# Moving the gates of half 0 from the end of one phase to the start of the next, with both instruction orders drawn up anew

## The chip, the cores and the metric

The kernel runs on one core of one Trainium2 chip. The metric is the device time of one execution in microseconds (us), the median of three runs. A core has five instruction streams that matter here: TensorE (PE: matrix products; PEld is its weight load), VectorE (DVE), ScalarE (ACT), GpSimd (POOL, which issues the indirect gathers) and SyncE (SP, which issues the plain transfers). Each stream runs its instructions strictly in the order in which they were written and waits at semaphores for the others.

## The reference, cut to what matters

Four layers are applied to x (64 graphs of 128 nodes, 128 features, so 8192 nodes), each a graph part and a mixture-of-experts part, each added to x. The change touches the gates of layer 1's mixture. They come from an attention over 524,288 random edges of the flattened nodes:

```python
# _L1_ffn_ref, shortened; x_flat is 8192 x 128, four heads of four experts
h = (x_flat @ W_gat).reshape(M, HEADS, NUM_EXPERTS)
e = leaky_relu(a_src[src] + a_dst[dst], 0.2)            # per edge and head
ee = exp(e - segment_max(e, dst)[dst]); alpha = ee / segment_sum(ee, dst)[dst]
agg = segment_sum(h[src] * alpha, dst) + b_gat          # per node: 16 numbers
scores = layernorm(agg).reshape(.., HEADS, NUM_EXPERTS).mean(1)
w = softmax(top_k(scores, 2))                           # the gates of a node
out = sum over experts: gate * (gelu(x @ W1[e] + b1[e]) @ W2[e] + b2[e])
```

## The kernel before, in words

The nodes are 64 tiles of 128, handled as 16 groups of 4 tiles or 8 turns of 8 tiles. For the edge attention they form two halves of 32 tiles.

**Phase one** (`phase_a`) runs layers 0 and 1 up to the expert results of layer 1. Groups go through two at a time; beside them DVE sorts the edges by target. When the last group is out, three things are left. PE and ACT compute layer 1's experts for all groups: tasks `v1` and `v2`, whose results go to memory. POOL fetches, for pairs of tiles of half 0, the rows of the source nodes: tasks `rows` (function `pair_rows`, line 80, one indirect gather per slot of a tile), and the own rows of half 1 (task `own`, line 976). DVE folds each pair into running maximum, sum and denominator: task `edge` (the logits, lines 138 to 148), then `fall` (one Exp on ACT, line 1450), then `total` (the sums, lines 162 to 171). Row buffers exist four times in this phase, and `rows` of pair b waits for `total` of pair b-4. After the last `total` comes task `gates`: `further_sums` (a branch; it has work only where a node has more edges than slots), `settle_half` (lines 258 to 262) and `half_gates` (lines 2823 to 2844, with one Exp on ACT at line 1454). Task `begin` (lines 215 to 232) starts the sums of half 1 from the node's own row; it needs the own rows of half 1. Then all engines meet, and phase two's block starts.

**Phase two** (`phase_c`) needs the gates at once: task `load2` brings the expert results of a turn, task `sum` (line 2475) adds them to x, each times its gate; then `lift`, `climb`, `enter_end`, `adj`, `xt`, `agg`, `conv`, `settle` are layer 2's graph part, and `route`, `mark`, `list` decide which node goes to which expert. POOL fetches a pass's nodes (task `pull`, line 2160), PE transposes them and runs the experts in passes of 256 nodes (`flip`, `raise`, `lower`, line 2206), DVE takes the result (`take`, lines 2618 and 2622), POOL gathers the results back (`gather`). Layer 3 follows the same plan. Passes of layer 2's expert that all nodes share are put between the routed ones by the table `SHARED_AFTER`: entry t says after how many routed passes the shared passes of turn t come.

Beside this, phase two fetches the source rows of half 1 on POOL (`rows`, two buffers only, so pair b waits for pair b-2) and folds them on DVE (`edge`, here logits, Exp and sums in one piece). After the last one comes task `late`: the gates of half 1, the same code as `gates`. The sums of turns 4 to 7 need it.

**What sets the order.** Each phase has a list of tasks with their needs (`work_a`, `work_c`), a duration for each part of a task on its engine (`LONG_A`, `LONG`) and a landing time for transfers. `engine_orders` places the tasks in time with these figures. An engine that is free takes, of the tasks that are ready then, the one with the highest worth, so it is never left idle while something is ready. The worth is the longest path that follows the task, plus an offset for its kind from `PREFER_A` or `PREFER_C`: a pair (a, b), where task k of n gets a + b k / n. Kinds in `WHOLE` are placed in one piece. The result is a fixed sequence for each engine; what the chip then takes doesn't change it.

Of the kernel before, what the change touches and what calls it, by code (L numbers as in the profile page):

```python
# [12 lines left out]
P = 128  # L13
D = 128
NODES = 64 * P
NT = NODES // P
# [3 lines left out]
GROUPS = NT // GT  # L20
# [442 lines left out]
def sort_plan():  # L463
# [68 lines left out]
WHOLE = ("begin", "gates")  # L532
PREFER_A = {
    "adjT": (45.0, 63.0), "att": (9.0, 45.0), "begin": (-111.0, 44.0), "c1": (-41.0, 107.0), "c2": (-28.0, 18.0), "clear": (-52.0, -137.0),
    "comb": (-11.0, -36.0), "count": (-34.0, 30.0), "cv": (-45.0, -28.0), "dist": (130.0, -30.0), "edge": (60.0, 45.0), "encode": (41.0, -21.0),
    "ends": (-15.0, 31.0), "fall": (46.0, 56.0), "fetch": (116.0, -6.0), "fill": (35.0, 0.0), "first": (-22.0, -67.0), "fold": (66.0, 30.0),
    "gate1": (71.0, 0.0), "gate2": (-98.0, 93.0), "gate3": (51.0, 110.0), "gates": (-7.0, -74.0), "gb": (22.0, -49.0), "ghn": (7.0, 1.0),
    "gin": (93.0, 51.0), "gt": (18.0, -12.0), "hh": (37.0, 4.0), "index": (-35.0, 0.0), "keep": (-142.0, -36.0), "keys": (8.0, 0.0),
    "l0agg": (66.0, 79.0), "l0out": (32.0, -12.0), "last": (206.0, 29.0), "lg": (-90.0, -2.0), "lists": (-10.0, -13.0), "load": (65.0, 36.0),
    "loada": (-71.0, 44.0), "most": (-14.0, -2.0), "msg": (-22.0, -23.0), "nmp": (-35.0, 58.0), "nn": (122.0, 65.0), "norm0": (84.0, -53.0),  # L540
    "norm1": (-4.0, 142.0), "norm2": (5.0, -2.0), "norm3": (72.0, 2.0), "o": (40.0, 0.0), "ot": (-5.0, -25.0), "out": (-46.0, -9.0),
    "own": (-36.0, 11.0), "prepare": (0.0, -4.0), "r": (23.0, -15.0), "res": (2.0, 0.0), "rh": (27.0, 46.0), "rows": (20.0, 26.0),
# [7 lines left out]
def work_a():  # L550
# [15 lines left out]
        "l0out": lambda g: [("l0agg", g), ("prepare", 0)] + back("hh", g - 2),  # L566
# [15 lines left out]
        "gates": lambda k: [("total", AT_BATCHES - 1)],  # L582
# [11 lines left out]
        "c1": lambda g: [("xt2", g)],  # L594
        "se": lambda g: [("xt2", g), ("fold", 0)] + back("keep", g - 2),
# [39 lines left out]
    for h in range(HALVES):  # L635
# [4 lines left out]
                   "v1": CHUNKS1 * GROUPS, "v2": EXPERTS1 * GROUPS, "res": EXPERTS1 * GROUPS, "own": owns, "last": 1, "clear": 1, "begin": HALVES, "rows": AT_BATCHES * PIECES_OF_PAIR, "edge": AT_BATCHES, "fall": AT_BATCHES, "total": AT_BATCHES, "gates": 1, "xin": XINS})  # L640
# [156 lines left out]
def phase_a(nc, env, edge_index, weights):  # L797
# [10 lines left out]
    scalar_items = [(n, k) for n, k in orders[ACTE] if n not in ("begin", "fall", "gates")]  # L808
    vector_items = [(n, k) for n, k in orders[DVE] if n not in ("prepare", "fold", "encode", "sort", "index", "clear", "begin", "edge", "total", "gates")]
    pool_items = [(n, k) for n, k in orders[POOL] if n.startswith("stats")]  # L810

    with ExitStack() as ctx:
# [12 lines left out]
        gates_asked, gates_answered = sem("gates_diff_ready"), sem("gates_exp_ready")  # L825
# [13 lines left out]
        R, L, FX, O, G = env.first_edge_room, env.begin_room, env.kept_tiles, env.first_further_room, env.first_gate_room  # L839
# [116 lines left out]
        def _(pool):  # L956
# [22 lines left out]
            for what, k in orders[POOL]:  # L979
# [22 lines left out]
                elif what == "gates":  # L1002
                    further_gathers(pool, env, O, 0)
# [286 lines left out]
        def _(act):  # L1290
# [90 lines left out]
            for what, k in orders[ACTE]:  # L1381
# [66 lines left out]
                elif what == "fall":  # L1448
                    act.wait_ge(logits, asking["edge", k])
                    go(R.weights[k % 2], R.logits[k % 2], ACT.Exp).then_inc(weighed, 1)  # L1450
                elif what == "gates":
                    further_weights(nc, act, env, O, 0)
                    act.wait_ge(gates_asked, 1)
                    go(G.top.diff_exp[:, :], G.top.diff[:, :], ACT.Exp).then_inc(gates_answered, 1)

        @block.vector
        def _(dve):
# [180 lines left out]
            for what, k in orders[DVE]:  # L1638
# [43 lines left out]
                elif what == "total":  # L1682
                    edge_sums(nc, dve, env, R, k, 0, link, weighed, rows_used, weighing["fall", k])
                elif what == "gates":
# [158 lines left out]
def batch_of(turn, layer):  # L1843
# [4 lines left out]
    "rows": [(POOL, 7.5)], "edge": [(DVE, 3.9), (ACTE, 0.4), (DVE, 4.1)], "late": [(POOL, 0.3), (DVE, 19.0), (ACTE, 0.3), (DVE, 13.0)],  # L1848
# [13 lines left out]
WHOLE_C = ("edge", "late", "route")  # L1862
PREFER_C = {
    "adj": (-148.0, -240.0), "agg": (215.0, 35.0), "back": (-127.0, 39.0), "blend": (31.0, 14.0), "blend_end": (-147.0, -85.0),
    "climb": (-275.0, 275.0), "compare": (145.0, 292.0), "conv": (63.0, -144.0), "ease": (-21.0, 381.0), "ease_end": (-96.0, -219.0),
    "edge": (266.0, 132.0), "enter_end": (67.0, 320.0), "experts": (-211.0, -268.0), "f2_score": (-28.0, 249.0), "f2_xt": (-1.0, 129.0),
    "f3_score": (290.0, -218.0), "f3_xt": (49.0, -10.0), "fetch": (-47.0, 217.0), "flip": (-57.0, 66.0), "g3_xt": (105.0, 219.0),
    "gather": (-32.0, -138.0), "gather_last": (-185.0, -261.0), "late": (164.0, 322.0), "leave": (-53.0, 214.0), "lift": (-23.0, -44.0),
    "lift_end": (-149.0, -247.0), "list": (25.0, 127.0), "load2": (24.0, 5.0), "load3": (-494.0, 50.0), "lower": (-74.0, 47.0), "mark": (59.0, 99.0),
    "mask": (-113.0, -62.0), "mix": (306.0, -136.0), "project": (-33.0, 13.0), "pt": (358.0, 33.0), "pull": (94.0, 5.0), "raise": (206.0, 69.0),  # L1870
    "route": (-229.0, 78.0), "rows": (-460.0, -104.0), "save": (-510.0, -503.0), "settle": (184.0, 154.0), "settle_end": (-285.0, 46.0),
    "soften": (401.0, 180.0), "store": (-5.0, -440.0), "sum": (-336.0, 44.0), "take": (118.0, 26.0), "xt": (-12.0, 223.0)}
SHARED_AFTER = (0, 0, 6, 13, 19, 31, 40, 80)
# [21 lines left out]
def work_c():  # L1895
# [13 lines left out]
    needs = {  # L1909
# [1145 lines left out]
```

## Time and profile before

| | us |
|---|---|
| median of 3 runs | 2918.04 |
| lowest and highest run | 2912.92, 2920.19 |
| span of the profiled execution, first to last instruction | 2906.4 |
| median less span (what lies around the span, if the profiled execution is like the median) | 11.6 |

| engine | busy us | share of the span |
|---|---|---|
| PE | 2279.4 | 78% |
| PEld | 1686.0 | 58% |
| DVE | 1857.1 | 64% |
| ACT | 1379.7 | 47% |
| POOL | 1327.1 | 46% |

The profiled execution's own time outside the profiler is not given, so its span stands for it. The shares are averages over stretches with different limits; the rows further down split the span by stage. Phase two's first transfer is issued at 1528.8 us, which is taken as the border between the phases.

### The profile page before, as it was taken

How to read it: one execution, taken by the hardware profiler on the slowest of the kernel's cores; microseconds unless marked ns; L12 is line 12 of the kernel's file. 1: busy time of each engine (PE TensorE's matmuls, PEld its weight loads, DVE VectorE, ACT ScalarE, POOL GpSimd, SP SyncE). 2: the span in 40 equal slices, each digit the busy share in tenths (PEclk: the TensorE clock that was granted, in tenths of full speed). 3: DMA queues.
4: the chain of work that ended last, by engine and by line, in shares of the span. 5: the costliest groups of instructions: out<-in, count | busy, mean ns of one | idle time of the engine just before them, and what ended most of it. 6: DMA issues, size and time to landing. Idle time of an engine off the chain costs nothing. (4 is left out here: it accounts for less than half of the span.)

```text
span 2906.4 us, 41877 instructions
## 1 busy us (share of the span) xinstructions
PE 2279.4 (78%) x12152; PEld 1686.0 (58%) x12152; DVE 1857.1 (64%) x4712; ACT 1379.7 (47%) x3040; POOL 1327.1 (46%) x1219
## 2 busy tenths in 40 slices
PE   4888898989888879888821717579999998999990
PEld 3444444545545445555511616568888888888980
DVE  5988998776978847433367674377465476665312
ACT  3544556555646354455521506355646534444540
POOL 1020111010101066646765667723745747767776
PEclk9998999989898979899965758789999998998995
DMA  4010101000100111422213223233636536565762
GB/s 148 1 38 1 31 1 31 5 27 1 31 11 20 26 38 29 138 74 77 75 34 116 57 69 104 45 100 113 178 85 160 161 80 187 136 159 137 189 157 75
DMA packets 282475, 228.42 MB, mean 79 GB/s; under 512 B 90029, under 2 KB 234399, under 8 KB 281330
## 3 DMA queue, kind: packets, MB, share of 16 engines
q1 hardware_dynamic: 247442, 179.50, 21.1%
q0 software_dynamic: 34784, 46.03, 7.9%
q8 instruction: 104, 1.70, 0.2%
q14 instruction: 145, 1.19, 0.1%
HBM read 162.95 MB, written 63.70 MB: 78 GB/s over the span
## 5 line engine op out<-in xcount | busy, mean ns | idle before, releaser
L983 POOL TENSOR_TENSOR a_rstd<-a_var,minus_half 128x4 f32<-128x4 f32 x64 | 120.8, 1888 | 911.9 <-DVE a_var L1537 904.4
L1628 DVE TENSOR_TENSOR room<-room 128x1024 f32<-128x1024 f32 (+1 forms) x356 | 489.9, 1392 | 23.2 <-ACT room L1379 13.3
L2160 POOL DMA_INDIRECT c_slots<-sent,c_tokens_of_slots x340 | 354.9, 1044 | 197.1 <-PE bank L2331 100.6
L2425 ACT ACTIVATE weights_f<-bank,c_expert_b 128x256 f32<-128x256 f32 x680 | 276.8, 470 | 190.3 <-PE bank L2206 190.0
L2206 PE MATMUL bank<-c_experts_w,weights_f 128*128 x2720 | 345.2, 282 | 18.8 <-ACT weights_f L2425 11.6
L2206 PEld LDWEIGHTS bank<-c_experts_w,weights_f 128*128 128x128 f32 x2720 | 336.9, 198 | 30.6 <-issue 26.4
L2206 PE MATMUL bank<-c_slots_t,c_expert_w 128*128 128x256 f32 x1360 | 342.4, 397 | 12.2 <-ACT weights_f L2425 6.0
L2206 PEld LDWEIGHTS bank<-c_slots_t,c_expert_w 128*128 128x128 f32 x1360 | 255.6, 198 | 48.9 <-issue 16.7
L1013 PE MATMUL bank<-a_h1p,weights_a 128*128 128x512 f32 x544 | 249.8, 608 | 2.8 <-ACT a_dist_exp L1356 2.8
L2622 DVE TENSOR_TENSOR c_made<-bank,c_expert_b 128x256 f32<-128x256 f32 x170 | 72.1, 424 | 261.1 <-PE bank L2206 241.4
L80 POOL DMA_INDIRECT got_room<-table_dram,own_rows x184 | 191.5, 1041 | 75.4 <-issue 75.4
L80 POOL DMA_INDIRECT room<-table_dram,own_rows x178 | 180.0, 1011 | 94.5 <-issue 94.5
L1013 PE MATMUL bank<-a_xt,weights_a 128*128 128x512 f32 (+1 forms) x352 | 199.4, 661 | 19.0 <-DVE a_conv L1578 8.8
L1013 PEld LDWEIGHTS bank<-a_h1p,weights_a 128*128 128x128 f32 x544 | 102.9, 195 | 120.9 <-issue 114.9
L1013 PEld LDWEIGHTS bank<-weights_f,a_h 128*128 128x128 f32 x1024 | 128.2, 202 | 71.8 <-ACT a_h L1332 69.1
L1013 PE MATMUL bank<-weights_f,a_h 128*128 128x128 f32 x1024 | 137.2, 290 | 27.2 <-ACT a_h L1332 27.2
L2175 POOL DMA_INDIRECT got_room<-made,c_places x128 | 131.5, 1028 | 38.7 <-issue 36.6
L2175 POOL DMA_INDIRECT room<-made,c_places x128 | 129.7, 1013 | 38.9 <-issue 36.8
L1013 PE MATMUL bank<-spare_tiles,weights_f 128*128 128x512 f32 x256 | 129.1, 615 | 16.5 <-ACT a_h L1332 16.4
L2415 ACT ACTIVATE c_slots_t<-bank 128x256 f32<-128x256 f32 x170 | 65.5, 385 | 131.6 <-PE bank L2331 129.3
L1013 PEld LDWEIGHTS bank<-weights_a,a_h 128*128 128x128 f32 x768 | 98.3, 196 | 38.6 <-issue 17.9
L1013 PEld LDWEIGHTS bank<-a_xt,weights_a 128*128 128x128 f32 (+1 forms) x352 | 63.0, 199 | 97.6 <-issue 50.8
(529 smaller groups left out, 4563.7 us busy)
## 6 DMA issues: line engine op xcount, KB each, us to landing
c_expert_w<-in_weights_c SPq DMA_DIRECT2D x170, 256.0 KB
made<-c_made SPq DMA_DIRECT2D x170, 128.0 KB
results_dram<-a_results SPq DMA_DIRECT2D x64, 256.0 KB
room<-results_dram SPq DMA_DIRECT2D x16, 1024.0 KB, 7.4
c_expert_b<-in_f_b SPq DMA_DIRECT2D x170, 64.0 KB
room<-in_adj SPq DMA_DIRECT2D x32, 256.0 KB
sent<-c_rows_to_send SPq DMA_DIRECT2D x32, 256.0 KB, 3.8
c_slots<-sent,c_tokens_of_slots POOLq DMA_INDIRECT x340
```

The lines of the kernel that those rows point to most:

```text
L80: pool.indirect_dma_start(out=dst, out_offset=None, in_=env.rows_dram, in_offset=bass.IndirectOffsetOnAxis(ap=index, axis=0), bounds_check ...
L983: rstd.did(g_.tensor_tensor(st.rstd[:, :], st.var[:, :], env.minus_half[:, 0:GT], ALU.pow), what, k)
L1013: return nc.tensor.matmul(out, lhsT=lhsT, rhs=rhs, start=start, stop=stop, skip_group_check=True)
L1628: v.tensor_tensor((dv[:, :, 0, :], other(dv))[j], sv[:, :, 0, :], other(sv), (ALU.min, ALU.max)[j]).then_inc(sort_step, 1)
L2160: pool.indirect_dma_start(out=XS[p.r % S_BUFS][:, j, :], out_offset=None, in_=env.sent_dram[p.q], in_offset=bass.IndirectOffsetOnAxis(ap=T ...
L2175: pool.indirect_dma_start(out=rooms[turn % 2][:, c, t, :], out_offset=None, in_=env.made_dram[q], in_offset=bass.IndirectOffsetOnAxis(ap=P ...
L2206: return nc.tensor.matmul(out, lhsT=lhsT, rhs=rhs, start=start, stop=stop, skip_group_check=True)
L2415: go(XST[p.r % 2][:, :], XB[:, 0:SLOT], ACT.Copy).then_inc(flip_copied, 1)
L2425: go(H[p.m % 2][:, c, :], U[c // 2][:, (c % 2) * SLOT:(c % 2 + 1) * SLOT], func, bias=bias).then_inc(hidden, 1)
L2622: ins = v.tensor_tensor(YB[p.r % Y_BUFS][:, :, :], y, bcast(B2[p.r % W_BUFS][:, :], [P, SLOT_TILES, D], 1), ALU.add)
```

## The change

Task `gates` leaves phase one. Phase two gets a task `early`, which needs nothing and does the same for half 0 as `late` does for half 1; every `sum` now needs `early`, and so does `late`. The buffers of `early` lie in a part of `room` that phase two doesn't load into at its start, and in the own rows of half 0. Three groups of tasks get one more order constraint (`l0out`, `c1`, `se`: group 1 after group 0). All offsets of both phases and four of the eight entries of `SHARED_AFTER` have other values.

```diff
-    "gates": [(POOL, 0.5), (DVE, 20.0), (ACTE, 0.3), (DVE, 13.0)], "most": [(POOL, 2.0)],
+    "most": [(POOL, 2.0)],
...
-        "gates": lambda k: [("total", AT_BATCHES - 1)],
...
-        "l0out": lambda g: [("l0agg", g), ("prepare", 0)] + back("hh", g - 2),
+        "l0out": lambda g: [("l0agg", g), ("prepare", 0)] + back("hh", g - 2) + back("l0out", min(g, 1) - 1),
...
-                elif what == "gates":
-                    further_sums(nc, dve, env, O, 0)
-                    settle_half(nc, env, link, 0)
-                    half_gates(nc, dve, env, link, G, env.first_pick, env.first_picked, 0, gates_asked, gates_answered)
...
-WHOLE_C = ("edge", "late", "route")
+WHOLE_C = ("edge", "early", "late", "route")
...
-SHARED_AFTER = (0, 0, 6, 13, 19, 31, 40, 80)
+SHARED_AFTER = (0, 0, 6, 7, 21, 31, 36, 88)
...
+        "early": lambda k: [],
...
-        "late": lambda k: [("edge", AT_BATCHES - 1)],
-        "sum": lambda k: [("load2", k // EXPERTS1)] + before("sum", k - 1) + ([("late", 0)] if k // EXPERTS1 * PAIR >= HALF else []),
+        "late": lambda k: [("edge", AT_BATCHES - 1), ("early", 0)],
+        "sum": lambda k: [("load2", k // EXPERTS1)] + before("sum", k - 1) + [("early", 0)] + ([("late", 0)] if k // EXPERTS1 * PAIR >= HALF else []),
...
+        early, late = (0, env.early_further_room, env.early_gate_room, *env.early_picks), (1, env.further_room, G, PICK, PICKED)
...
-                        sp.wait_ge(late_gates, 1)
+                        sp.wait_ge(gates_ready, 2)
...
-                elif what == "late":
-                    further_sums(nc, dve, env, env.further_room, 1)
-                    settle_half(nc, env, link, 1)
-                    half_gates(nc, dve, env, link, G, PICK, PICKED, 1, late_asked, late_answered)
-                    dve.sem_inc(late_gates, 1)
+                elif what in ("early", "late"):
+                    half, room, gate, pick, picked = early if what == "early" else late
+                    further_sums(nc, dve, env, room, half)
+                    settle_half(nc, env, link, half)
+                    half_gates(nc, dve, env, link, gate, pick, picked, half, gates_asked, gates_answered)
+                    dve.sem_inc(gates_ready, 1)
...
+        early_room, early_rows = room[:, NT * P // 2:NT * P // 2 + 2 * quarter], env.own_rows[:, 0:HALF, :].rearrange("p t f -> p (t f)")
+        env.early_further_room = FurtherRoom(early_room)
```

Of the offsets, these are spoken of below (pairs a, b as above):

| kind | before | after |
|---|---|---|
| `fall` (phase one, ACT) | 46, 56 | 2316, 4713 |
| `v1` (phase one, PE and ACT) | -100, 43 | -6226, 4640 |
| `v2` (phase one, PE and ACT) | 112, -69 | 204, -1364 |
| `rows` (phase one, POOL) | 20, 26 | -113, 1826 |
| `own` (phase one, POOL) | -36, 11 | -3324, -1891 |
| `early` (phase two, DVE) | none | 2108, 900 |
| `edge` (phase two, DVE) | 266, 132 | -1531, 1434 |
| `sum` (phase two, DVE) | -336, 44 | -2284, -802 |
| `rows` (phase two, POOL) | -460, -104 | -521, 212 |
| `pull` (phase two, POOL) | 94, 5 | -200, -1808 |

## Rows read from the trace of the kernel before

**Rows 1.** busy (instructions) by stage: PE, PEld, DVE, ACT, POOL, PEclk, DMA share, GB/s.

```profile
0.00:1040.00 1040.00, 861.65 (x3435) 494.87 (x3436) 845.88 (x1612) 533.43 (x1170) 122.79 (x80) 0.91 0.09 27
1040.00:1477.00 437.00, 375.48 (x1763) 242.05 (x1762) 201.47 (x591) 233.99 (x379) 293.31 (x281) 0.94 0.26 72
1477.00:1529.00 52.00, 0.00 (x0) 0.00 (x0) 43.08 (x91) 1.89 (x6) 31.16 (x30) 0.51 0.10 19
1529.00:1560.00 31.00, 2.23 (x8) 1.43 (x8) 20.17 (x76) 1.56 (x3) 14.53 (x13) 0.50 0.76 263
1560.00:1740.00 180.00, 69.21 (x417) 60.26 (x418) 129.70 (x384) 54.83 (x116) 120.86 (x114) 0.66 0.20 51
1740.00:1911.00 171.00, 103.40 (x610) 91.36 (x610) 86.84 (x250) 75.61 (x166) 118.05 (x111) 0.79 0.27 67
...
2100.00:2810.00 710.00, 670.07 (x4535) 614.45 (x4535) 387.76 (x1211) 356.01 (x901) 467.17 (x446) 0.95 0.57 146
2810.00:2907.00 97.00, 21.50 (x141) 19.36 (x139) 20.06 (x70) 9.39 (x23) 66.70 (x66) 0.62 0.37 94
```

**Rows 2.** timeline of DVE at the end of phase one.

```profile
1489.83 0.19 DVE L171 TENSOR_TENSOR att_acc<-att_acc,room 128x32 f32<-128x32 f32 x1
...
1492.11 0.23 DVE L258 TENSOR_SCALAR att_den<-att_den 128x128 f32<-128x128 f32 x1 [2.09 <-issue]
...
1522.13 0.29 DVE L215 TENSOR_TENSOR room<-own_rows 128x128 f32<-128x128 f32 x1
...
1527.62 0.69 DVE L232 TENSOR_TENSOR att_acc<-att_acc,room 128x512 f32<-128x512 f32 x1
```

**Rows 3.** timeline of POOL over the same stretch, into phase two.

```profile
1478.60 0.99 POOL L976 DMA_INDIRECT own_rows<-table_dram,node_id  x1 [0.30 <-issue]
...
1511.22 1.69 POOL L976 DMA_INDIRECT own_rows<-table_dram,node_id  x1 [0.30 <-issue]
...
1515.82 1.00 POOL L976 DMA_INDIRECT own_rows<-table_dram,node_id  x1 [0.30 <-issue]
...
1528.83 1.97 POOL L2180 MEMSET got_room<- 128x1104 f32 x2 [12.01 <-POOLq L812]
...
1557.63 2.97 POOL L2148 TENSOR_TENSOR c_rstd_lift<-c_var_lift,minus_half 128x16 f32<-128x16 f32 x1 [12.36 <-DVE c_var_lift L2451]
```

**Rows 4.** DMA issues, 1515 to 1520 us; last number: us from issue to landing.

```profile
own_rows<-table_dram,node_id POOLq DMA_INDIRECT x2, 2.4
```

**Rows 5.** own-row gathers on POOL, before 1491.6 us and after it.

```profile
L976 POOL DMA_INDIRECT own_rows<-table_dram,node_id x10 | 10.0, 999 | 3.0 <-issue 3.0
...
L976 POOL DMA_INDIRECT own_rows<-table_dram,node_id x18 | 20.0, 1111 | 5.5 <-issue 5.5
```

**Rows 6.** groups on POOL, 1204 to 1478.5 us.

```profile
L80 POOL DMA_INDIRECT room<-table_dram,own_rows x178 | 180.0, 1011 | 94.5 <-issue 94.5
```

**Rows 7.** waits, 1204 to 1478 us: total us, times, longest.

```profile
DVE room L162 <- ACT room L1450: 150.6, 15, 16.6
```

**Rows 8.** timeline of DVE at the start of phase two.

```profile
1538.02 8.87 DVE L2475 SCALAR_TENSOR_TENSOR x<-room,gates,x 128x128 f32<-128x128 f32 x32 [9.71 <-DMA room<-results_dram]
...
1546.92 0.19 DVE L138 TENSOR_SCALAR got_room<-own_rows 128x46 f32<-128x46 int32 x1
```

**Rows 9.** groups on POOL, 1529 to 1869 us.

```profile
L80 POOL DMA_INDIRECT got_room<-table_dram,own_rows x184 | 191.5, 1041 | 75.4 <-issue 75.4
L2160 POOL DMA_INDIRECT c_slots<-sent,c_tokens_of_slots x24 | 25.0, 1041 | 7.1 <-issue 7.1
```

**Rows 10.** timelines: first pull, last row, late gates.

```profile
1735.95 1.00 POOL L2160 DMA_INDIRECT c_slots<-sent,c_tokens_of_slots  x1 [0.30 <-issue]
...
1867.12 1.00 POOL L80 DMA_INDIRECT got_room<-table_dram,own_rows  x1 [0.30 <-issue]
...
1880.72 0.46 DVE L258 TENSOR_SCALAR att_den<-att_den 128x128 f32<-128x128 f32 x1 [2.06 <-issue]
...
1911.88 1.40 DVE L2475 SCALAR_TENSOR_TENSOR x<-room,gates,x 128x128 f32<-128x128 f32 x5
```

More of the change, by code:

```diff
@@ L528 @@
     "clear": [(DVE, 8.0)], "begin": [(DVE, 3.5), (ACTE, 0.7), (DVE, 3.5)], "rows": [(POOL, 8.5)], "edge": [(DVE, 3.2)], "fall": [(ACTE, 0.45)], "total": [(DVE, 4.6)], "xin": [(SP, 0.6)],
-    "gates": [(POOL, 0.5), (DVE, 20.0), (ACTE, 0.3), (DVE, 13.0)], "most": [(POOL, 2.0)],
+    "most": [(POOL, 2.0)],
     "v1": [(PE, 0.9), (ACTE, 0.65)], "v2": [(PE, 2.2), (ACTE, 0.65)], "res": [(SP, 0.6)], "own": [(POOL, 5.3)]}
 HOP = 0.15
-WHOLE = ("begin", "gates")
+WHOLE = ("begin",)
 PREFER_A = {
[L534 to L542, printed above, removed]
[4 rows of a table removed]
@@ new lines @@
+    "adjT": (-201.0, -1696.0), "att": (1414.0, 1683.0), "begin": (-3830.0, -503.0), "c1": (-1941.0, 2299.0), "c2": (-725.0, -876.0),
+    "clear": (1117.0, 3203.0), "comb": (3018.0, -114.0), "count": (2762.0, -65.0), "cv": (5282.0, 3913.0), "dist": (-2691.0, -620.0),
+    "edge": (-1173.0, -659.0), "encode": (1579.0, 961.0), "ends": (-1403.0, 488.0), "fall": (2316.0, 4713.0), "fetch": (-3685.0, 788.0),
+    "fill": (5199.0, -51.0), "first": (68.0, 1676.0), "fold": (2840.0, 1050.0), "gate1": (1045.0, -2255.0), "gate2": (-2574.0, -2026.0),
@@ L639, in work_a @@
                    "fill": len(fills), "index": len(INDEX), "count": FIRST_KEYS // FIRST_COLS, "sums": 1, "save": 1, "first": FIRSTS, "ends": HALVES, "lists": HALVES, "most": HALVES,
-                   "v1": CHUNKS1 * GROUPS, "v2": EXPERTS1 * GROUPS, "res": EXPERTS1 * GROUPS, "own": owns, "last": 1, "clear": 1, "begin": HALVES, "rows": AT_BATCHES * PIECES_OF_PAIR, "edge": AT_BATCHES, "fall": AT_BATCHES, "total": AT_BATCHES, "gates": 1, "xin": XINS})
+                   "v1": CHUNKS1 * GROUPS, "v2": EXPERTS1 * GROUPS, "res": EXPERTS1 * GROUPS, "own": owns, "last": 1, "clear": 1, "begin": HALVES, "rows": AT_BATCHES * PIECES_OF_PAIR, "edge": AT_BATCHES, "fall": AT_BATCHES, "total": AT_BATCHES, "xin": XINS})
     long = lambda n, k: sort_long(units[k]) if n == "sort" else [(DVE, INDEX[k][1])] if n == "index" else LONG_A[n]
@@ L807, in phase_a @@
     tensor_items = orders[PE]
-    scalar_items = [(n, k) for n, k in orders[ACTE] if n not in ("begin", "fall", "gates")]
-    vector_items = [(n, k) for n, k in orders[DVE] if n not in ("prepare", "fold", "encode", "sort", "index", "clear", "begin", "edge", "total", "gates")]
+    scalar_items = [(n, k) for n, k in orders[ACTE] if n not in ("begin", "fall")]
+    vector_items = [(n, k) for n, k in orders[DVE] if n not in ("prepare", "fold", "encode", "sort", "index", "clear", "begin", "edge", "total")]
     pool_items = [(n, k) for n, k in orders[POOL] if n.startswith("stats")]
@@ L1847 @@
 LONG = {
-    "rows": [(POOL, 7.5)], "edge": [(DVE, 3.9), (ACTE, 0.4), (DVE, 4.1)], "late": [(POOL, 0.3), (DVE, 19.0), (ACTE, 0.3), (DVE, 13.0)],
+    "rows": [(POOL, 7.5)], "edge": [(DVE, 3.9), (ACTE, 0.4), (DVE, 4.1)], "early": [(POOL, 0.5), (DVE, 19.0), (ACTE, 0.3), (DVE, 13.0)], "late": [(POOL, 0.3), (DVE, 19.0), (ACTE, 0.3), (DVE, 13.0)],
     "load2": [(SP, 2.0)], "sum": [(DVE, 2.25)], "lift": [(DVE, 2.7), (POOL, 3.2)], "lift_end": [(DVE, 0.3), (ACTE, 3.9)], "climb": [(ACTE, 3.9)], "enter_end": [(DVE, 2.5)],
@@ L1861 @@
 NORMS = ("lift", "settle", "ease", "blend")
-WHOLE_C = ("edge", "late", "route")
+WHOLE_C = ("edge", "early", "late", "route")
 PREFER_C = {
[L1864 to L1872, printed above, removed]
@@ new lines @@
+    "flip": (2924.0, -3126.0), "g3_xt": (-329.0, -222.0), "gather": (-658.0, -712.0), "gather_last": (-2410.0, -3681.0), "late": (1458.0, 3211.0),
+    "leave": (-513.0, -2093.0), "lift": (6686.0, 3813.0), "lift_end": (7808.0, 1948.0), "list": (4605.0, -1470.0), "load2": (-255.0, -2160.0),
+    "load3": (3637.0, -2491.0), "lower": (-338.0, -249.0), "mark": (728.0, 3025.0), "mask": (2264.0, 2132.0), "mix": (1380.0, 2627.0),
+    "project": (1708.0, 1145.0), "pt": (2331.0, 1471.0), "pull": (-200.0, -1808.0), "raise": (910.0, 1351.0), "route": (-3497.0, 5218.0),
@@ L1876, in mark_list @@
+    "rows": (-521.0, 212.0), "save": (1551.0, 2444.0), "settle": (6056.0, -1240.0), "settle_end": (-2895.0, -164.0), "soften": (-6434.0, -701.0),
+    "store": (1517.0, 6309.0), "sum": (-2284.0, -802.0), "take": (4798.0, -236.0), "xt": (-3201.0, -3055.0)}
+SHARED_AFTER = (0, 0, 6, 7, 21, 31, 36, 88)
 def mark_list():
@@ L2187, in _ @@
                     pair_rows(pool, env, R.rows[b % 2], HALF // AT_TILES + b, piece, edge_rows_in[b % 2])
-                elif what == "late":
-                    further_gathers(pool, env, env.further_room, 1)
+                elif what in ("early", "late"):
+                    half, room, *_ = early if what == "early" else late
+                    further_gathers(pool, env, room, half)
                 elif what in NORMS:
```

56 lines of the change are left out of this document (32 added, 24 removed), and 8 rows, old and new, of the table PREFER_A.

## The prediction

> **What bounds the kernel now.** I read the page's slices first: PE is busy nearly everywhere except in a valley around the border of the phases and at the very end. Then the busy time by stage, to see who works where PE doesn't; then timelines of DVE and POOL at the border; last, groups and waits of the gathers. By stage [rows 1] the reader sees four regimes. To 1040 us PE (862) and DVE (846) are both busy four fifths of the time. From 1040 to 1477 PE does layer 1's experts while POOL fetches the rows of half 0. From 1477 to 1911 PE works 175 us of 434. From 2100 to 2810 it works 670 of 710: that stretch is bound by PE, and time is won there only by giving PE less left-over work or by starting earlier. The last 97 us are gathers on POOL.
>
> At the border nothing but POOL and DVE works. The last own-row gather ends on POOL at 1516.8 [rows 3]; on DVE the sums of half 0 end at 1490.0, the gates start after a branch of 2.1 at 1492.1 and end at 1522.1, `begin` of half 1 runs to 1528.3 [rows 2], and phase two starts at 1528.8 [rows 3]. So DVE's gates end last, but only some 5 us after the gathers that `begin` needs as well.
>
> In phase two the gates of half 1 end the valley: rows end on POOL at 1868.1, `late` runs on DVE from 1880.7, and the first sum behind it starts at 1911.9 [rows 10].
>
> **The change, part by part.** All sums are made against the span of 2906.4; the median of the runs is 11.6 above it, and I carry that along unchanged.
>
> *Gates out of phase one.* DVE loses 1490.0 to 1522.1, 32.1 us [rows 2]. It doesn't gain them: `begin` still waits for the last own rows. Their last gather is issued by 1516.8 [rows 3] and the issues there land 2.4 us after issue [rows 4], say at 1519.2 at the latest. `begin` takes 1528.3 - 1522.1 = 6.2, so the end comes at 1525.4 instead of 1528.3: -3. Bounds: 0 if some transfer of SP ends last instead, -11.5 if POOL's own gathers were ahead of the rows and the sums hid behind them as `begin` did. I take -3, since `own` drops to -3324 and stays behind the rows. What is late next is POOL. The branches of `gates` on POOL and ACT go with it; POOL shows no gather of theirs and its idle time at 1516.8 covers them.
>
> *Gates into phase two.* `early` needs nothing, everything that DVE could do instead waits for a transfer or for `early`, so it comes first: 32.1 us. Before, DVE did nothing until 1538.0, because the expert results were still landing [rows 8]; that is 9.2 us after the phase's start, and it covers as much. The first `sum` therefore starts 23 us later within its phase, and with it `lift`, layer 2's graph part, the routing and the first pull. POOL loses nothing meanwhile: it fills its two row buffers, 11.5 gathers a pair (184 gathers for 16 pairs) at some 1.30 us, 2 x 15 = 30 us, without needing DVE. Before, it stood idle for 12.4 us behind `lift`'s root [rows 3], a wait for the first sums. SP's order has `load2` first in either case, and its later waits for the gates ask for both halves, which `late` sets last. ACT waits 18 us for `early`'s logits; behind it stand only copies of `adj`, whose users wait for the sums anyway, and ACT is busy 1.6 us of 31 there [rows 1].
>
> Are the 23 us on the path? The cover is PE's idle time: 111 us from 1560 to 1740 and 68 from 1740 to 1911 [rows 1]. What ends the valley is the chain of row gathers, `edge`, `late`, and it starts on POOL at once. So the delay of turns 0 to 3 costs nothing as long as their passes still fit before `late` is done, and up to 23 if none of it does. I take 0, nearest to the row with 68 us idle in the stretch where the passes run.
>
> A wait is not new on DVE's queue, but an in-order block is: 32 us in which no `edge` can run. Two full buffers on POOL are 30 us, so they meet; the bound is 2 to 8 us of POOL standing for its third pair, inside the terms below.
>
> *Row gathers of half 0, refilled order.* 178 gathers have 94.5 us of idle time before them; 0.30 each is the gap between any two, 53.4; the remaining 41 is standing [rows 6]. The reason is in the waits: DVE's `total` waited 150.6 us in 15 waits for the Exp of `fall` on ACT [rows 7], and POOL's fifth pair waits for the first `total`. `fall` stood in ACT's queue behind activations of `v1` and `v2`. In the new offsets `fall` rises to 2316 and more and `v1` falls to -6226, so where both are ready the Exp now goes first. But the waits come also from the planner's figures: it holds a piece of rows for 8.5 us, 17 a pair, where the trace has 178 / 16 x 1.31 = 14.5, so its Exps come late in the sequence whatever their worth. Bounds -41 and 0; I take a third, -13. POOL's end, and so the phase's, moves with it.
>
> *Row gathers of half 1.* The same count: 75.4 - 184 x 0.30 = 20 us standing, and the 12.4 above [rows 3, 9]. 24 pulls, 31 us at 1.30, were issued ahead of the last row [rows 9]. Before, a pull's offset was about 550 above that of rows; now it is 321 above for the first and falls by 1808 over the list (85 pulls of layer 2 and as many of layer 3), so pulls after about the 25th stand lower and the earlier ones have less lead. `late` can come up to 12 + 31 = 43 us sooner, but that only moves work of PE, since the passes of those pulls then come behind it. Bounds -43 and +8; I take -6, half of the 12.4 that goes for certain.
>
> *The rest of both orders and `SHARED_AFTER`.* No row of before shows them. From below: the 178 us that PE is idle before 1040 and 40 from 2100 to 2810 [rows 1] can't all go, a tenth of them would be -22. From above: an order that makes the 1040 us of the group pipeline 2 to 4% longer costs 21 to 42. I take 0.
>
> Sum: -3 + 0 - 13 - 6 + 0 = -22, a span of 2884, a median of 2896.
>
> *A rule that speaks against it.* The own-row gathers before the gates took 0.999 us each, the 18 beside them 1.111 [rows 5]: 0.11 each, 2.0 in all; for the 23 row gathers beside `early` that is 2.6, and 2.0 of it goes from phase one. The Trainium skill, "SBUF — State Buffer", section "Who interferes with whom", says that a DVE copy or tensor_scalar in a two-port mode locks GpSimd out, so that it can't write its descriptors. The section on the bandwidth-pool intuition there gives about 620 ns alone and 3100 beside such a copy; by that figure I estimate 23 x 2.5 = 57 us more for `early`. The trace disagrees by a factor of twenty.
>
> **Rivals.**
> - *The refill pays in full.* Both kinds of standing go (-41, and -20 for half 1) beside the -3: -64, 2854. For it: the waits are large and the new offsets point at them. Against: they come partly from durations that didn't change.
> - *Nothing comes of it.* The gates only change places: POOL ended nearly as late as DVE before, so -3, and a few us of standing at the third pair: 2915. For it: the rows of 1516.8 and 1522.1.
> - *`early` passes through.* Turn 0 starts 23 us later, and the passes of its batch don't fit in front of `late`. It decides from the point where the last pass of batch 0 would end behind `late`; before, the first pull came at 1736, 175 us ahead of `late`'s end [rows 10], and those passes filled 103 of the 171 us at a granted clock of 0.79. Price: +23 - 3 = +20, 2938. This is slower than before.
> - *The new order suits the planner and not the chip.* The group pipeline loses 2 to 4% by other waits: +21 to +42 less some 3: 2936 to 2957, middle 2946.
> - *A gather locked by DVE.* At worst each of the 23 gathers beside `early` takes what the longest beside the gates took, 1.69 us [rows 3] and so 0.7 more: +16, which eats most of the -22: 2912.
>
> **How the numbers follow.** About 0.3%, 9 us, is what can be told from no change. Chances: the forecast 0.38 (its own range 2872 to 2908), paid in full 0.15, nothing 0.15, passes through 0.17, order unsuited 0.13, lock 0.02. Faster by over 0.3%: 0.38 + 0.15 = 0.53; within: 0.15 + 0.02 = 0.17; slower: 0.17 + 0.13 = 0.30. The range goes from 2845, which leaves out the far third of the case paid in full, to 2949, which leaves out the far half of the unsuited order: some 0.12 outside.
>
> **What would show it.** Right: phase two's first transfer at about 1513 (1525 less the standing); DVE begins it with L258 and not with L2475; POOL issues two pairs of rows without a gap and not the root of `lift`; the rows of half 0 have clearly less than 94 us of idle time before them; `late`'s gates end no later after the phase's start than the 383 us of before. Wrong: if `total` waits for `fall` as long as before, the -13 falls; if PE's stretch without gaps begins more than 10 us later after the phase's start, `early` passes through; if the last group leaves the pipeline later than before, it is the order.

## The result, and the profile after

The changed kernel takes 2903.74 us (median of 10 runs, 2899.03 to 2906.78) against 2911.71 us for the kernel before (10 runs): a ratio of 0.9972, 95% interval 0.9961 to 0.9984, or 8 us less. That is faster, as forecast, and inside the range, but a third of the -22 that the sum gave; by 0.28% it lies just inside what was called no change. The profiled execution has a span of 2903.7 us and a time of 2905.51 us. So 1.8 us lie around a span, and not the 11.6 us of the table of the time before. With 1.8 us around it, the profiled execution of the kernel before took some 2908.2 us, at the fast end of its ten runs (2907.64 to 2920.19), while that of the changed kernel lies 1.8 us above its median. From that alone a difference of the two profiles can be some 5 us off.

First the stages. Each answer is cut at the start of phase two, at the end of the late gates, at the end of PE's last pass and at the end; columns as in [rows 1]. Before:

```profile
1528.80:1910.50 381.70, 174.84 (x1034) 153.05 (x1034) 236.43 (x706) 132.00 (x285) 253.61 (x236) 0.71 0.27 75
1910.50:2833.40 922.90, 867.38 (x5922) 796.03 (x5922) 512.28 (x1648) 478.36 (x1202) 577.62 (x546) 0.96 0.56 145
2833.40:2906.40 73.00, 0.00 (x0) 0.00 (x0) 17.94 (x65) 0.00 (x0) 48.76 (x49) 0.52 0.27 75
```

After:

```profile
1517.20:1895.80 378.60, 177.14 (x1036) 156.69 (x1036) 263.82 (x761) 134.21 (x286) 247.26 (x230) 0.68 0.26 71
1895.80:2832.90 937.10, 870.47 (x5920) 801.19 (x5920) 511.95 (x1647) 484.63 (x1208) 589.38 (x554) 0.95 0.55 144
2832.90:2903.70 70.80, 0.00 (x0) 0.00 (x0) 17.97 (x65) 0.00 (x0) 47.14 (x47) 0.54 0.28 76
```

Phase two starts 11.6 us sooner and is 1386.5 us long instead of 1377.6, 8.9 more. The valley is 3 us shorter, PE has issued the same number of matmuls at its end (1036 and 1034), and the stretch behind it is 14 us longer: PE is idle there for 66.6 us instead of 55.5.

The end of phase one on DVE, against [rows 2]: totals, then a wait for the own rows, then `begin`; phase two opens with the gates (L258), and the first `sum` comes 48.0 us after the border instead of 9.2.

```profile
1484.94 0.19 DVE L171 TENSOR_TENSOR att_acc<-att_acc,room 128x32 f32<-128x32 f32 x1
1510.06 0.29 DVE L215 TENSOR_TENSOR room<-own_rows 128x128 f32<-128x128 f32 x1 [24.93 <-DMA own_rows<-table_dram,node_id]
...
1519.31 0.23 DVE L258 TENSOR_SCALAR att_den<-att_den 128x128 f32<-128x128 f32 x1 [3.08 <-issue]
...
1547.56 1.22 DVE L2842 TENSOR_REDUCE gates<-own_rows 128x32 f32<-128x1024 f32 x1
...
1556.70 0.19 DVE L171 TENSOR_TENSOR att_acc<-att_acc,got_room 128x32 f32<-128x32 f32 x1
...
1565.19 8.93 DVE L2470 SCALAR_TENSOR_TENSOR x<-room,gates,x 128x128 f32<-128x128 f32 x32
```

POOL over the same stretch, against [rows 3]. The last own row is issued at 1507.5 instead of 1515.8. In phase two POOL waits 7.6 us in the branch of `early`, issues 10 gathers, which are the first two pairs, and then stands 17.0 us: the third pair needs the room of the first, and the first edge ends on DVE at 1556.9.

```profile
1507.53 1.00 POOL L976 DMA_INDIRECT own_rows<-table_dram,node_id  x1 [0.31 <-issue]
1517.23 1.98 POOL L2173 MEMSET got_room<- 128x1104 f32 x2 [8.71 <-POOLq L813]
1526.77 1.00 POOL L80 DMA_INDIRECT got_room<-table_dram,own_rows  x1 [7.56 <-issue]
...
1539.90 1.00 POOL L80 DMA_INDIRECT got_room<-table_dram,own_rows  x1 [0.30 <-issue]
1557.88 1.13 POOL L80 DMA_INDIRECT got_room<-table_dram,own_rows  x1 [16.99 <-issue]
```

The rows of half 0 have 10 us less idle time than in [rows 6], and DVE's waits for their Exps are 7 us shorter (16 waits and 151.1 us before over this window). One batch of four own rows has also moved from behind these rows to in front of them: the rows start at 1211.2 us instead of 1205.9 and end at 1476.8 instead of 1478.3, and 24 own-row gathers follow instead of 28. The late gates begin 2.9 us sooner within phase two than in [rows 10], with 14 pulls ahead of the last row instead of 24.

```profile
L80 POOL DMA_INDIRECT room<-table_dram,own_rows x178 | 181.4, 1019 | 84.4 <-issue 84.4
DVE room L162 <- ACT room L1448: 143.9, 16, 16.5
```

```profile
1854.06 1.00 POOL L80 DMA_INDIRECT got_room<-table_dram,own_rows  x1 [0.30 <-issue]
1866.21 0.23 DVE L258 TENSOR_SCALAR att_den<-att_den 128x128 f32<-128x128 f32 x1 [2.00 <-issue]
1896.83 2.19 DVE L2470 SCALAR_TENSOR_TENSOR x<-room,gates,x 128x128 f32<-128x128 f32 x8
```

### The profile page after: what moved, and what is told of

It reads as the page before. It is cut to its first block and busy times, and to the rows that moved or that the text cites. A ratio compares the mean times of both kernels' runs of the same rounds, so it can differ in the third digit from the quotient of the medians.

```text
span 2903.7 us, 41896 instructions
## 1 busy us (share of the span) xinstructions
PE 2274.9 (78%) x12152; PEld 1685.5 (58%) x12152; DVE 1857.3 (64%) x4712; ACT 1387.2 (48%) x3046; POOL 1321.5 (46%) x1219
## 5 line engine op out<-in xcount | busy, mean ns | idle before, releaser
L983 POOL TENSOR_TENSOR a_rstd<-a_var,minus_half 128x4 f32<-128x4 f32 x64 | 111.9, 1748 | 922.7 <-DVE a_var L1531 915.7
L2200 PE MATMUL bank<-c_slots_t,c_expert_w 128*128 128x256 f32 x1360 | 333.9, 389 | 11.5 <-ACT weights_f L2420 5.7
L1011 PE MATMUL bank<-a_h1p,weights_a 128*128 128x512 f32 x544 | 243.3, 595 | 2.7 <-ACT a_dist_exp L1354 2.7
L1011 PE MATMUL bank<-a_xt,weights_a 128*128 128x512 f32 (+1 forms) x352 | 209.5, 688 | 16.5 <-DVE a_conv L1572 12.4
L429 PE MATMUL bank<-ident,room 128*128 128x128 f32 x192 | 32.8, 315 | 132.2 <-DVE room L2481 76.0
L1011 PEld LDWEIGHTS bank<-weights_a,a_h 128*128 128x128 f32 x768 | 102.7, 202 | 47.4 <-issue 19.5
```

The costliest lines, as they stand in the source:

```text
L429: ins = nc.tensor.transpose(bank[0:n, j * P:(j + 1) * P], src[:, j, 0:n], ident[:, :])
L983: rstd.did(g_.tensor_tensor(st.rstd[:, :], st.var[:, :], env.minus_half[:, 0:GT], ALU.pow), what, k)
L1011: return nc.tensor.matmul(out, lhsT=lhsT, rhs=rhs, start=start, stop=stop, skip_group_check=True)
L2200: return nc.tensor.matmul(out, lhsT=lhsT, rhs=rhs, start=start, stop=stop, skip_group_check=True)
```

## The experiments

All in one table; the ratio is to the kernel before, run beside each. The other columns are read from each run's trace: when phase two starts, when POOL starts the third pair of rows and when the late gates end (both after that start), and how long phase two is.

| kernel | median us | ratio, 95% interval | phase two from | third pair | late ends | phase two |
|---|---|---|---|---|---|---|
| before | 2911.7 | | 1528.8 | 32.0 | 381.7 | 1377.6 |
| after | 2903.7 | 0.9972 (0.9961 to 0.9984) | 1517.2 | 40.7 | 378.6 | 1386.5 |
| gates_back | 2895.1 | 0.9946 (0.9932 to 0.996) | 1526.2 | 22.0 | 360.5 | 1371.2 |
| old_orders | 2946.9 | 1.0132 (1.0113 to 1.015) | 1524.1 | 45.5 | 381.1 | 1420.7 |
| new_first_order | 2907.7 | 0.9994 (0.9985 to 1.0003) | 1525.2 | 31.8 | 382.7 | 1378.5 |
| shared_old | 2943.7 | 1.0114 (1.0098 to 1.0129) | 1517.8 | 40.7 | 383.2 | 1421.0 |
| sums_between | 2907.0 | 0.9987 (0.9975 to 1.0) | 1515.2 | 40.7 | 379.9 | 1390.0 |
| rows_ahead | 2903.6 | 0.9982 (0.9972 to 0.9992) | 1514.9 | 40.8 | 379.0 | 1390.0 |
| gates_split | 2885.3 | 0.992 (0.9907 to 0.9934) | 1516.0 | 22.3 | 359.9 | 1367.5 |
| own_between | 2879.0 | 0.9887 (0.9872 to 0.9903) | 1490.6 | 40.7 | 379.1 | 1389.5 |
| own_between_back | 2896.7 | 0.9956 (0.9942 to 0.9969) | 1525.8 | 22.1 | 356.3 | 1363.4 |
| rows_plan | 2879.9 | 0.9893 (0.9878 to 0.9909) | 1500.5 | 40.8 | 374.8 | 1385.9 |
| own_begin | 2873.7 | 0.9873 (0.9858 to 0.9888) | 1488.9 | 40.7 | 375.3 | 1385.6 |
| own_begin_split | 2879.2 | 0.9895 (0.988 to 0.991) | 1509.2 | 22.3 | 360.2 | 1366.9 |

**Move and orders apart.** gates_back keeps both new orders and puts the gates back:

```diff
 orders, _ = engine_orders(work_a(), WHOLE, PREFER_A)
+for e, behind in ((DVE, ("begin", 1)), (ACTE, ("begin", 1)), (POOL, ("own", 12))):
+    orders[e].insert(orders[e].index(behind), ("gates", 0))
...
 orders, _ = engine_orders(work_c(), WHOLE_C, PREFER_C)
+orders = [[t for t in order if t[0] != "early"] for order in orders]
```

> Both new orders kept, instruction for instruction; only the gates of half 0 stand at the end of phase one again, and nothing of them in phase two. Phase one, all theories: DVE's totals end at 1485, so the gates end near 1517 and begin of half 1 near 1523; phase two starts at about 1524 instead of 1517.2, +7. Phase two is what is asked. Theory A (POOL stands for the third and fifth pair of rows because the first edge is queued behind early on DVE; 17.0 and 10.4 us of POOL's idle time): without early the third pair starts some 9 to 13 us sooner in its phase and the valley ends as much sooner, phase two 1377 instead of 1386.5, in all -3 against the changed kernel: 2901. Rival B (early costs nothing, as I forecast): phase two within 3 us of 1386.5, in all +7: 2911. Rival C (early passes through in full): phase two 23 to 39 us shorter, in all -16 to -32: 2872 to 2888.

2895.1 us, 8.7 less than the changed kernel (7.6 by the two ratios). With both orders in place the move loses. Phase one is 9.0 us longer, phase two 15.3 shorter by these two traces. Without `early` the first edge waits only for its rows, 12.88 us, and POOL stands 6 us for its third pair instead of 17. Two views, DVE and POOL of gates_back:

```profile
1540.12 0.35 DVE L141 TENSOR_TENSOR got_room<-got_room,own_rows 128x184 f32<-128x184 f32 x1 [12.88 <-DMA got_room<-table_dram,own_rows]
...
1547.04 0.19 DVE L171 TENSOR_TENSOR att_acc<-att_acc,got_room 128x32 f32<-128x32 f32 x1
```

```profile
1526.18 2.02 POOL L2186 MEMSET got_room<- 128x1104 f32 x2 [15.90 <-POOLq L815]
...
1548.21 1.13 POOL L80 DMA_INDIRECT got_room<-table_dram,own_rows  x1 [5.95 <-issue]
```

Of the 18.7 us by which the third pair is late (40.7 against 22.0), 18.1 are still there at the end of the late gates (378.6 against 360.5). `early` is 32 us, less the 13 in which DVE has no rows yet.

The third pair is not all that moves. The first edge (32.6 us into phase two against 13.9), the first `sum` (48.0 against 29.1) and the root for `lift` on POOL (69.8 against 51.0) come 18.7 to 18.9 us later as well. So the whole of DVE's queue moves by one amount, and POOL, which stands some 10 us for that root in either kernel, follows it at two places. Which of the two holds the end of the valley is not separated. POOL of after, then of gates_back:

```profile
1587.04 2.99 POOL L2141 TENSOR_TENSOR c_rstd_lift<-c_var_lift,minus_half 128x16 f32<-128x16 f32 x1 [10.43 <-issue]
```

```profile
1577.16 2.95 POOL L2154 TENSOR_TENSOR c_rstd_lift<-c_var_lift,minus_half 128x16 f32<-128x16 f32 x1 [9.83 <-issue]
```

old_orders is the changed kernel with the old offsets and shared places (and without the new order constraint of `l0out`; the other two stay); new_first_order is the kernel before with phase one's new offsets and order constraints alone:

```diff
-PREFER_A = {"adjT": (-201.0, -1696.0), ...
-PREFER_C = {"adj": (204.0, -896.0), ...
-SHARED_AFTER = (0, 0, 6, 7, 21, 31, 36, 88)
+PREFER_A = {"adjT": (45.0, 63.0), ...
+PREFER_C = {"adj": (-148.0, -240.0), ...
+SHARED_AFTER = (0, 0, 6, 13, 19, 31, 40, 80)
```

```diff
-PREFER_A = {"adjT": (45.0, 63.0), ...
+PREFER_A = {"adjT": (-201.0, -1696.0), ...
```

> The move alone: the offsets and shared places of before in both phases, early with an offset of 0. Phase one, by my own sum: starts phase two 3 us sooner than before, 1525.4; rival: the whole -11.6 seen at the border comes from the move and not from the new offsets, 1517. Phase two: forecast 1378 (early costs nothing), theory A (POOL's third and fifth pair stand behind early) 1387 to 1391, passes through 1401 to 1417. The order is filled anew around early, so that up to 10 us either way may be the filling. In all: forecast 2908, theory A 2918, passes through 2930 to 2946.

> The kernel before with the new order of phase one alone (the gates stay in phase one; phase two's list is that of before, place for place). gates_back, which has both new orders, was 17 us faster than before by the medians, 9 by the profiled runs. Theory J (phase one ends with the gates on DVE in either, 2.7 us sooner; what is won comes from phase two's order): 2906 to 2909, phase two within 4 us of the 1377.6 of before. Rival K (half or more of the 17 comes from phase one): 2896 to 2902, phase two starting at 1520 or before.

old_orders is 35 us slower than before, just beyond what was expected if `early` passes through (2946.9 against at most 2946 in all, 1420.7 against at most 1417 in phase two). Its first pull comes 270.8 us into phase two (207.1 before), and the stages show the passes missing from the valley, 765 matmuls instead of 1034:

```profile
1524.10:1905.20 381.10, 128.44 (x765) 114.05 (x765) 255.99 (x728) 103.26 (x227) 239.84 (x220) 0.63 0.22 60
1905.20:2875.70 970.50, 909.04 (x6191) 834.58 (x6191) 522.46 (x1679) 499.80 (x1255) 599.62 (x565) 0.95 0.55 144
```

The sign is that rival's, the size isn't: it was priced at 23 us, and here phase two is 43 us longer and the first sum comes 44 us later (52.8 us into the phase against 9.2). The list was drawn up anew around `early`, and how much of the 43 us comes from that is not separated. Its late gates end no later than before (381.0), though its third pair starts 13.5 us later: 16 pulls stand ahead of the last row instead of 24.

new_first_order came out as theory J has it, and nothing is won that can be told: DVE's gates end the phase, 3.6 us sooner than before. So with the gates in phase one, the gain of the new orders is phase two's.

**The shared places alone**, in the changed kernel:

```diff
-SHARED_AFTER = (0, 0, 6, 7, 21, 31, 36, 88)
+SHARED_AFTER = (0, 0, 6, 13, 19, 31, 40, 80)
```

> The changed kernel with the shared passes at their old places (0, 0, 6, 13, 19, 31, 40, 80). In the changed kernel PE is idle 66 us between the end of late and its last pass, 55 before. Theory D (the new places of the shared passes, 88 for the last turn above all, give those 11 us away): 2893, with PE's idle time there near 55. Rival E (it is the fill as a whole, any other places give a list that is no better): within 5 us of the changed kernel or slower, 2900 to 2925, PE's idle time there 60 or more.

Neither: 40 us slower, beyond both ranges. PE has issued 50 matmuls fewer by the end of the valley (986) and is idle for 85.5 us behind it instead of 66.6. Offsets and places belong together, it seems; which of the four changed places does it was not tried.

**What makes the third pair late.** sums_between and rows_ahead move one entry each of the changed kernel's phase two:

```diff
+orders[DVE].remove(("edge", 1))
+orders[DVE].insert(orders[DVE].index(("sum", 3)) + 1, ("edge", 1))
```

```diff
+orders[POOL].remove(("early", 0))
+orders[POOL].insert(orders[POOL].index(("rows", 3)) + 1, ("early", 0))
```

> The changed kernel with one edit in DVE's order of phase two: the second edge stands behind the first four sums and not ahead of them. The first sum comes 8 us sooner (phase start +40 instead of +48), the second edge 9 us later. Theory A (the chain of row gathers sets the end of the valley, POOL needs the second edge only for its fourth pair, at about +55): within 4 us of the changed kernel, 2900 to 2908. Rival (the later sums of the first turns are what the valley's end and the passes wait for): -8, 2896.

> The changed kernel with the branch of early on POOL behind the first two pairs of rows and not ahead of them. POOL's first gather comes 6 us sooner (phase start +3.4 instead of +9.5). Theory A (it is DVE's queue, early ahead of the first edge, that makes the third pair late): the third pair starts at +40.7 as in the changed kernel and nothing is won, 2901 to 2907. Rival (POOL's wait in that branch passes through as well): the third pair at +34, in all 2898.

The first sum 8 us sooner wins nothing (2907.0). It is no clean test, though. POOL was expected to need the second edge at about +55, and it was ready for its fourth pair at +48.5: it stands 9.18 us for it instead of 0.61, and the root for `lift` comes 5.2 us later than in the changed kernel, not sooner. Whether later first sums cost something of their own stays open (sums_between, POOL):

```profile
1572.93 1.12 POOL L80 DMA_INDIRECT got_room<-table_dram,own_rows  x1 [9.18 <-issue]
...
1590.29 2.95 POOL L2143 TENSOR_TENSOR c_rstd_lift<-c_var_lift,minus_half 128x16 f32<-128x16 f32 x1 [7.14 <-issue]
```

POOL's branch out of the way wins nothing that can be told either (2903.6): POOL starts 6 us sooner and then stands 24.24 us instead of 17, for the third pair at the same place (rows_ahead, POOL):

```profile
1518.24 1.00 POOL L80 DMA_INDIRECT got_room<-table_dram,own_rows  x1 [1.36 <-issue]
...
1555.74 1.07 POOL L80 DMA_INDIRECT got_room<-table_dram,own_rows  x1 [24.24 <-issue]
```

So what makes the third pair late is DVE's queue: `early` ahead of the first edge. gates_split tests this from the other side. Only the last nine operations, which put the weights in place, go to phase two (one copy, which keeps the weights until then, is added):

```diff
-    cube = [P, HALF, HALF]
-    link(v.tensor_tensor(pick, ...
+    if half == 0:
+        link(v.tensor_copy(env.early_weights, by_expert))
+    else:
+        gates_by_place(nc, env, link, pick, picked, by_expert, half)
...
+                elif what == "early":
+                    gates_by_place(nc, env, link, *env.early_picks, env.early_weights, 0)
```

> gates_back with the last part of the gates alone (nine operations on DVE that put the weights in place, some 11 us) in phase two, first on DVE, and the rest, some 21 us, at the end of phase one. Theory A+F: in phase one the 21 us lie beside POOL's last own rows, which begin waits for in any case (until 1510), so phase two starts as in the changed kernel, 1517 to 1519; in phase two the 11 us lie beside the first gathers of rows, for which the first edge waits 12.9 us in gates_back, so phase two stays at 1371: in all 2888. Rival (any gates in phase two push POOL's third pair of rows back by as much): phase two 1382, in all 2899.

As expected, and some 15 us faster than the changed kernel by the two ratios. In phase one 4.0 of the 24.93 us of waiting are left, and in phase two the 11 us end ahead of the first rows, for which the first edge still waits 2.63 us (DVE of gates_split):

```profile
1508.80 0.29 DVE L215 TENSOR_TENSOR room<-own_rows 128x128 f32<-128x128 f32 x1 [4.00 <-DMA own_rows<-table_dram,node_id]
...
1526.08 1.22 DVE L2862 TENSOR_REDUCE gates<-own_rows 128x32 f32<-128x1024 f32 x1
1530.15 0.35 DVE L141 TENSOR_TENSOR got_room<-got_room,own_rows 128x184 f32<-128x184 f32 x1 [2.63 <-DMA got_room<-table_dram,own_rows]
```

**What ends phase one.** own_between puts the six own-row batches that stood last into POOL's standing; own_between_back does so with the gates at the end of phase one:

```diff
+    at_rows = (8, 10, 12, 14, 16, 18)
+    for k, row in zip(range(10, 16), at_rows):
+        orders[POOL].remove(("own", k))
+        orders[POOL].insert(orders[POOL].index(("rows", row)), ("own", k))
```

> The changed kernel with one edit in POOL's order of phase one: the six own-row batches that stood behind the last rows of half 0 (24 gathers, 1477 to 1507.5) stand one each in front of pairs 4 to 10, where POOL stood 5.2, 7.2, 7.6, 4.0, 3.6, 2.4 and 2.3 us. Theory F (phase one is bound by the number of POOL's gathers plus this standing, and since the gates have gone nothing else ends it): some 28 of the 32 us are filled, rows end near 1480, totals near 1489, and begin no longer waits for its rows: phase two starts at about 1496 instead of 1517, -21, in all 2883. Rival G (the standing is the price of the chain edge, fall, total under load, and each own batch pushes the rows back as far): rows end near 1507, phase two starts at 1517 to 1522, in all 2904 to 2909.

> The same edit of the own-row batches in the kernel with both new orders and the gates back at the end of phase one (gates_back, 2895). Theory F says that there DVE's gates end the phase and not POOL: totals near 1489 instead of 1485, gates, begin, so phase two starts at 1526 to 1530, in all 2894 to 2899. With own_between at 2883 the move of the gates would then be worth -12 instead of the +9 it cost. Rival: the gain of the own rows is the same in both, 2874.

25 us faster than the changed kernel in the one, nothing in the other. (A pair of rows has two pieces, so the six batches stand in front of pairs 4 to 9, counted from 0, and not of 4 to 10.) The standing is filled (54.2 us of idle time at 178 gathers are the gaps alone), the rows end at 1475.6, about as in the changed kernel (1476.8), and phase two starts 26.6 us sooner; with the gates there, POOL is done as early and waits for DVE 48 us long. With the own rows out of the way, then, the move of the gates is worth 18 us by the medians (phase one 35 us shorter, phase two 26 longer in the profiles), and it cost 8 to 9 without.

rows_plan changes one figure of the planner, and by it 146 places of ACT's list alone:

```diff
-"rows": [(POOL, 8.5)]
+"rows": [(POOL, 7.25)]
```

> The changed kernel with one figure of the first planner: a piece of rows of half 0 is held for 7.25 us instead of 8.5, as the trace has it (178 gathers at 1.31 in 32 pieces). Only ACT's list changes, 146 places from its item 784 of 954 on; the lists of the other engines are the same. Theory H (what the prediction said of the 31 us of POOL's standing that are left: total waits for an Exp that the list puts behind v1 and v2 of the experts, because the planner expects the rows later than they come): the standing falls by half or more, POOL's gathers end 15 or more sooner, and since they end the phase, phase two starts at 1500 or before: 2889 or less. Rival I (the waits are the length of the chain edge, fall, total itself): standing within 5 us of 31, phase two at 1515 to 1519, in all 2901 to 2907.

As theory H has it. The standing is 68.7 - 53.4 = 15.3 us instead of 31.0, the waits for `fall` fall by 26 us, phase two starts at 1500.5, half a us above the mark. First POOL and DVE of rows_plan, then POOL of own_between:

```profile
L80 POOL DMA_INDIRECT room<-table_dram,own_rows x178 | 182.6, 1026 | 68.7 <-issue 68.7
DVE room L162 <- ACT room L1448: 117.7, 16, 13.6
```

```profile
L80 POOL DMA_INDIRECT room<-table_dram,own_rows x178 | 181.8, 1021 | 54.2 <-issue 54.2
1490.65 1.98 POOL L2177 MEMSET got_room<- 128x1104 f32 x2 [15.07 <-POOLq L817]
```

**The best version, and whether the gains add.** own_begin is own_between with the first of these edits; own_begin_split takes both, and the split of the gates.

```diff
+for e, first in ((DVE, "edge"), (ACTE, "fall")):
+    orders[e].remove(("begin", 1))
+    orders[e].insert(orders[e].index((first, 15)), ("begin", 1))
...
+for e in (DVE, ACTE, POOL):
+    orders[e].append(("gates", 0))
```

> own_between (2879) with begin of half 1 ahead of the last edge and the last fall in the lists of DVE and ACT, and not behind the last total. Theory L (in own_between the chain on DVE, last total then begin, ends phase one, and DVE waits for rows between the last pairs): the 6 us of begin go beside the last rows, phase two starts at 1484 to 1486 instead of 1490.6, in all 2873. Rival (begin ahead of the last edge pushes the last total back as far): 2879.

> own_begin with the gates split as in gates_split: 21 us of them at the end of phase one, 11 in phase two. Theory A+F: nothing in phase one hides the 21 us any more (phase two starts at 1505 to 1509), and phase two is again 1367 to 1371, 19 us shorter than with the whole of the gates: in all 2873 to 2878, the same as own_begin. So 18 to 21 us of the gates stand on the path on either side, and the two gains do not add up. Rival (they add up): 2858.

own_begin is the fastest, 2873.7 us, 1.3% under the kernel before, but its reason holds only in part. DVE waited no more than 2.26 us for the last rows in own_between, so `begin` ahead of them pushes the last edge from 1476.8 to 1481.3, and phase two starts 1.8 us sooner, not 5. The rest of the difference to own_between is as large as the spread of its runs (2872.6 to 2882.5). The two gains don't add: phase two is 19 us shorter and starts 20 us later, and the time is 1 us above the range expected. Each of phase two's starts and lengths comes from one execution; the six kernels with the whole of the gates and the new order there, up to one entry, agree within 5 us (1385.6 to 1390.0).

## Why the prediction was right in sign and wrong in size

*The gates out of phase one, -3, and the rows of half 0, -13.* Right, to a few us: 11.6 of 16 are measured. `begin` did wait for the own rows behind the last gather, POOL was next, and the standing fell from 41 to 31 us, 10 of the 13 forecast. The reason given for what stays (durations of the planner that the offsets don't touch) is what rows_plan shows. The reason given for what goes, Exps ahead of `v1`, is not shown: the sign that I named for it, the waits of `total` for `fall`, fell by 7 us of 151 only, and the rows also start 5.3 us later. The two terms are no sum, however: new_first_order has the shorter standing and gets 3.6 us, since the gates on DVE cover it. Only the move uncovers POOL's end.

*`early` in phase two, 0.* This is the step that failed. It costs 15.3 us between after and gates_back; between the six kernels with all of the gates in phase two and the four with none or the last part (1363.4 to 1371.2), the difference of the means is 20.7. The bounds held (up to 23), the value did not. One error is in the sentence "Two full buffers on POOL are 30 us, so they meet", with 2 to 8 us of standing where 17.0 were measured. The 15 us were the mean of 16 pairs. The first two pairs have 10 gathers together, 13 us, as the trace of before had it already: POOL has issued both pairs 12.36 us before 1557.63 [rows 3], at 1545.3, 16.5 us after the phase's start. The other error is what it was measured against. I took the chain that ends the valley to start on POOL and to run on beside `early`. It runs through DVE from the first edge on, and what covers a block in front of that edge is the time in which DVE would have waited for its rows: 12.88 us in gates_back. The 11 us of gates_split lie inside it and cost nothing; `early` exceeds it by 19. PE's idle time was no cover: the valley itself ended 18 us later, with the same 1036 matmuls in it and 201.5 us of idle time instead of 182.6 in gates_back. The first sum, forecast 23 us later, came 38.8 us later, since the new list puts two edges ahead of it. The rival "`early` passes through" has its condition, passes that don't fit in front of `late`, in old_orders, but there at more than its price.

*The rows of half 1 and `late`, -6.* The place was right, the size was luck: with the gates kept in phase one, the new order ends the late gates 21 us sooner after the start of phase two (360.5 against 381.7), and phase two is 6.4 us shorter in gates_back. The last row comes 19.5 us sooner there. Ten pulls fewer stand ahead of it, 13 us, and POOL stands some 6 us less. Of the 12.4 us at `lift`'s root, half of which I called certain, 2.5 went: POOL still stands 9.83 us there, only later in its list. The other 15 us come back behind `late`, where PE is idle 68.2 us instead of 55.5 and busy 7 us longer (874.5 against 867.4, at a granted clock of 0.94 against 0.96), while what follows its last pass is 5 us shorter. That it is work of passes moved behind `late`, as I put it, is wrong: PE has issued as many matmuls by then in both. Which waits of the new list the idle time is stays open.

*The rest of the orders, 0.* Nothing more than the above is seen in total. But shared_old shows 40 us between two sets of places under the same offsets; the bounds -22 and +42 were about right, and the value near 0 was luck.

*The rule against the change* (the Trainium skill, "SBUF — State Buffer", "Who interferes with whom"): no run here shows a lock of that size. The ten gathers beside `early` took 1.14 us each against 1.04 for all 184, 1 us in all. That does not refute the rule, and "the trace disagrees by a factor of twenty" says too much: the rule is about a copy or a tensor_scalar, and beside these gathers DVE ran mainly tensor_tensor and tensor_reduce operations, and two tensor_scalars of 0.2 us each.

So in the profiled runs: -11.6 in phase one, -6.4 by phase two's order, +15.3 for `early`, together -2.7; the medians, over ten runs each, have -8, and the 5 us between the two come from the places of the two profiled executions among their runs. A test that I named was blind: the late gates do end sooner after the phase's start, since the new order's 21 us hide the 18 of `early`.

## What to carry to other kernels

Moving work from one phase to another is priced twice, and at both ends by the queue behind which it stands: here it freed 9 us where another engine was nearly as late, and cost 15 to 21 where the chain of the next phase ran through its engine. What covers a block placed first in an in-order queue is the time that its own engine would have waited there (13 us here), not how long another engine can go on without it; and where that is counted in buffers, count what the first buffers hold, not the mean over all. And where an engine stands in gaps, look for work of the same engine at the end of its list: filling the gaps with it gave three times as much as the whole change.

## What was not expected of the hardware

The runs show nothing of the chip's own that surprised; what did was the size of order effects. Two lists of the same instructions with the same offsets and four shared places changed are 40 us apart (2903.7 and 2943.7), about twice what `early` costs in phase two.
